# Probabilities of four sequences transposed by VectorE and DRAM, hidden features reordered for longer weight loads, sign of s0 moved into the split of the rows

### What does this kernel compute?

```python
def _conn_dense(kernel_bool, x):
    return x @ jnp.where(kernel_bool, 1.0, -1.0)

def ffn(x, k0, k1, k2, s0, s1, s2):          # k0 256x512, k1 512x512, k2 512x128
    h = jnp.concatenate([x, -x], axis=-1)
    h = jax.nn.relu(s0 * _conn_dense(k0, h)) * 2
    h = jax.nn.relu(s1 * _conn_dense(k1, h)) * 2
    return s2 * _conn_dense(k2, h)

def attn(x, W_qkv, b_qkv, W_vconv):          # x 8x256x128, float32
    q, k, v = jnp.split(x @ W_qkv + b_qkv, 3, axis=-1)
    scores = jnp.einsum('bid,bjd->bij', q, k) / np.sqrt(128)
    A = jax.nn.softmax(jnp.where(tril, scores, -jnp.inf), axis=-1)
    C = w0 * v_prev + w1 * v + w2 * v_next   # the three columns of W_vconv
    out = jnp.einsum('bij,bjc->bic', A, C)
    return out - diag(A)[:, :, None] * (w2 * v_next)

x = x + 0.5 * ffn(layernorm(x), ...)
x = x + attn(layernorm(x), ...)
x = x + 0.5 * ffn(layernorm(x), ...)
```

### What was edited?

- The exponentials of sequences 3, 4, 5 and 6 (the entries `(3, b)` of `TURNED`) are no longer transposed by TensorE and copied by ScalarE. VectorE transposes 32x32 blocks, four stores per sequence move them in DRAM, and one load writes `prob_t`.
- ffn1 of sequence 3 leaves `TURNED`: TensorE transposes its rows.
- In the nine feed-forward jobs that stay turned the normalised rows are written with the 32-column blocks of both row tiles side by side, so that a store moves runs of 64 elements instead of 32. The factor `XN_SCALE` goes into the variance, ScalarE only copies, and the low part is a subtraction on GpSimd instead of VectorE (`split_lo_turned`).
- Hidden features are ordered `(p c)` instead of `(c p)`: k1 and k2 are loaded in longer runs, and the steps that make w0 and w1 read with a stride of four bytes.
- For rows that TensorE transposes, the sign of s0 is part of the scale of the split, and layer 1 uses `w0_diff` directly; the signed `w0` is for turned jobs alone.
- Counters of the turned transfers are five semaphores in rotation. `WARM_UP` is 10 instead of 12, and one warm-up matmul is added later. All engines' orders of steps are changed; two stretches of TensorE's order are shown.

```diff
@@ -14,7 +14,7 @@
 P = 128
 LN_EPS = 1e-5
 MASKED = -1e30
-WARM_UP = 12
+WARM_UP = 10
 
 
 
@@ -37,7 +37,10 @@
 SCALAR_FFN = [(1, 4), (1, 5), (1, 6), (1, 7)] + [(2, b) for b in range(8)]
 
 
-TURNED = [(1, 3), (1, 4), (1, 5), (1, 6), (1, 7), (2, 0), (2, 1), (2, 2), (2, 3), (2, 4)]
+
+TURNED = [(1, 4), (1, 5), (1, 6), (1, 7), (2, 0), (2, 1), (3, 3), (3, 4), (2, 2), (2, 3), (3, 5), (3, 6), (2, 4)]
+
+TURN_SEMS = 5
 
 
 def macaron_kernel(nc, x, w_qkv, attn_cols, k0, k1, k2, scalars, out):
...
         xn = copies("xn", [P, T, D], F32, FFN_COPIES)
-        turned, xt_rows = copies("turned", [P, T, D], F32, FFN_COPIES), copies("xt_rows", [P, S], F32, FFN_COPIES)
-        turned_blocks = nc.dram_tensor("turned_blocks", [len(TURNED), P, T, P // 32, 32], F32, kind="Internal").ap()
+
+
+        turned, xt_rows = copies("turned", [P, Q, T, R], F32, FFN_COPIES), copies("xt_rows", [P, Q, T, R], F32, FFN_COPIES)
...
+        prob_turned = copies("prob_turned", [P, 3, Q, R], F32, ATTN_COPIES)
...
         def turn_number(job):
 
-            layer = 1 if job[3] < B else 2
+            layer = 0 if job[0] >= FFN_SLOTS else 1 if job[3] < B else 2
             return TURNED.index((layer, job[2])) if (layer, job[2]) in TURNED else None
 
         def turns_before(job):
 
-            slot, n = job[0], job[1]
-            before = [i for i in range(n) if FFN_JOBS[slot][i] in TURNED]
-            return len(before), sum((n - i) % (FFN_COPIES // FFN_SLOTS) == 0 for i in before)
+            if job[0] >= FFN_SLOTS:
+                return sum((0, b) in TURNED for b in range(job[2] % ATTN_SLOTS, job[2], ATTN_SLOTS))
+            return sum(j in TURNED for j in FFN_JOBS[job[0]][:job[1]])
+
+        def prob_turn(b):
+
+            return TURNED.index((3, b)) if (3, b) in TURNED else None
+
+        def prob_transposes(job):
+
+            return sum(prob_turn(b) is None for b in range(job[2] % ATTN_SLOTS, job[2], ATTN_SLOTS))
+
+        def wait_turned(engine, i, parts):
+
+            engine.wait_ge(blocks_moved[i % TURN_SEMS], 16 * (5 * (i // TURN_SEMS) + parts))
+
+        def by_blocks(rows):
+
+            return rows.rearrange("p q t r -> p t q r")
+
+        def normalised(job, dst, t):
+
+
+            if job[0] >= FFN_SLOTS or turn_number(job) is None:
+                return dst[:, t], x_sb[:, job[2], t]
+            return (dst[:].rearrange("p t (b j) -> p (t b j)", j=R).rearrange("p (b t j) -> p t b j", t=T, j=R)[:, t],
+                    x_sb[:, job[2], t].rearrange("p (b j) -> p b j", j=R))
+
+        def rows_ready(job):
+            k = job[0]
+            return turned_xn_ready[k] if k < FFN_SLOTS and turn_number(job) is not None else xn_ready[k]
...
             def keep_blocks(job):
 
-                c, i = ffn_copy(job), turn_number(job)
+                i = turn_number(job)
                 sp.wait_ge(turn_done, i + 1)
-                for q in range(P // 32):
-                    sp.dma_start(turned_blocks[i, :, :, q].rearrange("(b r) t j -> r t b j", r=32),
-                                 turned[c][32 * q:32 * q + 32].rearrange("r t (b j) -> r t b j", j=32)).then_inc(blocks_moved[c], 16)
+                if i >= TURN_SEMS:
+                    sp.wait_ge(blocks_moved[i % TURN_SEMS], 80 * (i // TURN_SEMS))
+                for q in range(Q):
+                    part = slice(R * q, R * q + R)
+                    if job[0] < FFN_SLOTS:
+                        dst = turned_blocks[i, :, q].rearrange("(b r) k -> r b k", r=R)
+                        src = turned[ffn_copy(job)][part].rearrange("r b t j -> r b (t j)")
+                    else:
+                        dst = turned_blocks[i].rearrange("(b r) q k -> r b (q k)", r=R).rearrange("r b (t q j) -> q r t b j", t=T, j=R)[q]
+                        src = xa_turned[attn_copy(job)][part]
+                    sp.dma_start(dst, src).then_inc(blocks_moved[i % TURN_SEMS], 16)
 
             def load_turned(job):
-                c, i = ffn_copy(job), turn_number(job)
-                sp.wait_ge(blocks_moved[c], 80 * turns_before(job)[1] + 64)
-                sp.dma_start(xt_rows[c][:], turned_blocks[i].rearrange("p t q j -> p (t q j)")).then_inc(blocks_moved[c], 16)
+                i, n = turn_number(job), job[1]
+                wait_turned(sp, i, 4)
+                if job[0] < FFN_SLOTS:
+                    dst = xt_rows[ffn_copy(job)][:].rearrange("p q t r -> p (q t r)")
+                else:
+                    dst = xt_attn[attn_copy(job)][:]
+                    if n >= ATTN_COPIES // ATTN_SLOTS:
+
+                        sp.wait_ge(scores_done[job[0] - FFN_SLOTS], n - ATTN_COPIES // ATTN_SLOTS + 1)
+                sp.dma_start(dst, turned_blocks[i].rearrange("p q k -> p (q k)")).then_inc(blocks_moved[i % TURN_SEMS], 16)
+
+            def keep_probs(job):
+                i = prob_turn(job[2])
+                sp.wait_ge(turn_done, i + 1)
+                if i >= TURN_SEMS:
+                    sp.wait_ge(blocks_moved[i % TURN_SEMS], 80 * (i // TURN_SEMS))
+                for q in range(Q):
+                    sp.dma_start(turned_probs[job[2], :, :, q].rearrange("(b r) m j -> r m b j", r=R),
+                                 prob_turned[attn_copy(job)][R * q:R * q + R]).then_inc(blocks_moved[i % TURN_SEMS], 16)
+
+            def load_probs(job):
+                i, n = prob_turn(job[2]), job[1]
+                wait_turned(sp, i, 4)
+                if n >= ATTN_COPIES // ATTN_SLOTS:
+
+                    sp.wait_ge(attn_out_done[job[0] - FFN_SLOTS], n - ATTN_COPIES // ATTN_SLOTS + 1)
+                sp.dma_start(prob_t[attn_copy(job)][:].rearrange("p m j -> p (m j)"),
+                             turned_probs[job[2]].rearrange("p m q j -> p (m q j)")).then_inc(blocks_moved[i % TURN_SEMS], 16)
...
             load_x(0)
             load_x(1)
             sp.dma_start(k0_u8[:], k0.rearrange("(c p) f -> p c f", p=P)).then_inc(k0_loaded, 16)
-            sp.dma_start(k1_u8[:], k1.rearrange("(c p) f -> p c f", p=P)).then_inc(k1_loaded, 16)
+            sp.dma_start(k1_u8[:], k1.rearrange("(p c) f -> p c f", p=P)).then_inc(k1_loaded, 16)
             load_x(2)
             sp.dma_start(wqkv[:], w_qkv.rearrange("p (c d) -> p c d", c=3)).then_inc(wqkv_loaded, 16)
             load_x(3)
             sp.wait_ge(consts_step, 3)
...
-            def rstd(job):
+            def variance(job):
+
                 k, n, _, i = job
                 pool.wait_ge(mv_done[k], T * (n + 1))
-                nc.gpsimd.tensor_tensor(ln_var[:, i], ln_mv[:, i, :, 1], eps[:], ALU.add).then_inc(var_done, 1)
+                if k < FFN_SLOTS and turn_number(job) is not None:
+                    nc.gpsimd.tensor_scalar(ln_var[:, i], ln_mv[:, i, :, 1], XN_SCALE ** -2, LN_EPS * XN_SCALE ** -2,
+                                            ALU.mult, ALU.add).then_inc(var_done, 1)
+                else:
+                    nc.gpsimd.tensor_tensor(ln_var[:, i], ln_mv[:, i, :, 1], eps[:], ALU.add).then_inc(var_done, 1)
+
+            def rstd(job):
+                k, _, _, i = job
+                variance(job)
                 pool.wait_ge(var_done, next(var_count))
                 nc.gpsimd.tensor_tensor(ln_rstd[:, i], ln_var[:, i], neg_half[:], ALU.pow).then_inc(rstd_done[k], 1)
 
...
+            def split_lo_turned(job):
+                s, n, c = job[0], job[1], ffn_copy(job)
+                pool.wait_ge(xt_hi_ready[s], n + 1)
+                nc.gpsimd.tensor_tensor(xt_lo[c][:].rearrange("p (t q r) -> p t q r", t=T, r=R), by_blocks(xt_rows[c][:]),
+                                        xt_hi[c][:].rearrange("p (t q r) -> p t q r", t=T, r=R), ALU.subtract).then_inc(turned_lo_ready[s], 1)
...
-                nc.gpsimd.tensor_scalar(w1[:, j], k1_u8[:, j], w1_mul[:], w1_add[:], ALU.mult, ALU.add).then_inc(w1_ready[j], 1)
+                nc.gpsimd.tensor_scalar(w1[:, j].rearrange("p (m f) -> p m f", m=FB), k1_u8[:, j].rearrange("p (f m) -> p m f", m=FB), w1_mul[:], w1_add[:], ALU.mult, ALU.add).then_inc(w1_ready[j], 1)
...
             rstd(ffn1(0))
             rstd(ffn1(1))
+            make_w1_block(2)
             make_w1_block(3)
-            make_w1_block(2)
+            rstd(ffn1(2))
+            make_w1_block(1)
+            rstd(ffn1(3))
+            make_w2()
+            rstd_shift(ffn1(4))
             negate_tap()
-            rstd(ffn1(2))
-            rstd(ffn1(3))
-            rstd_shift(ffn1(4))
             rstd_shift(ffn1(5))
-            make_w2()
             rstd_shift(ffn1(6))
             rstd_shift(attn(0))
+            split_lo_turned(ffn1(4))
             rstd_shift(ffn1(7))
             rstd_shift(attn(1))
+            split_lo_turned(ffn1(6))
+            split_lo_turned(ffn1(5))
             rstd_shift(attn(2))
...
             rstd_shift(ffn2(0))
             add_diagonal(attn(1))
+            split_lo_turned(ffn1(7))
             rstd_shift(attn(4))
+            rstd_shift(ffn2(1))
             conv_values(attn(2))
-            rstd_shift(ffn2(1))
```

(187 more changed lines are left out.)

441 lines of the change are left out of this document (221 added, 220 removed).

### What did one profiled run look like?

One profiled execution on the slowest core, in us unless ns is written; L12 is line 12 of the kernel. 1 busy time (PEld: TensorE's weight loads), 2 busy tenths in 40 slices (PEclk: granted clock), 3 DMA queues, 4 the chain that ended last, 5 costly groups with the idle time before them and its releaser, 6 DMA issues.

```text
span 119.9 us, 3078 instructions
## 1 busy us (share of the span) xinstructions
PE 115.3 (96%) x1101; PEld 101.5 (85%) x1101; DVE 97.2 (81%) x317; ACT 79.1 (66%) x194; POOL 71.9 (60%) x157
## 2 busy tenths in 40 slices
PE   6989999999999999999999999999999999999990
PEld 2358899999889988989998989998989998988990
DVE  1989998986998979987997899879986974577651
ACT  4079696869595984879767696759675818554110
POOL 4673464444489999999978989944976954000000
PEclk9999999999999999999999999999999999999999
DMA  2990222234435013133234434033270000000044
GB/s 87 208 277 1 33 66 41 66 48 112 125 76 137 22 44 87 50 72 102 42 93 136 104 49 101 11 93 98 33 218 9 0 3 0 5 0 0 0 140 128
DMA packets 24936, 8.74 MB, mean 73 GB/s; under 512 B 12488, under 2 KB 24920, under 8 KB 24920
## 3 DMA queue, kind: packets, MB, share of 16 engines
q1 hardware_dynamic: 24104, 8.47, 27.9%
q10 hardware_dynamic: 816, 0.07, 0.5%
HBM read 5.12 MB, written 3.42 MB: 71 GB/s over the span
## 4 chain that ended last, share of the span: by engine, by line
PE 91%; DMA 4%; SPq 2%; DVE 0%; issue 0%
PE ps_ffn L1026 19%; PE ps_ffn L1027 19%; PE ps_ffn L1037 5%; PE ps_ffn L1038 5%; PE ps_attn L1098 5%; PE ps_ffn L1014 5%; PE ps_ffn L1013 5%; PE ps_attn L1027 4%; PE ps_attn L1026 4%; DMA wqkv<-in_w_qkv 4%; PE ps_attn L1065 3%; PE ps_attn L1074 3%; PE ps_attn L1082 3%; PE ps_attn L1089 2%; PE ps_attn L1081 1%; PE ps_attn L998 1%
## 5 line engine op out<-in xcount | busy, mean ns | idle before, releaser
L1026 PE MATMUL ps_ffn<-h_hi,w 128*128 128x256 f16 x208 | 46.8, 273 | 0.0
L1027 PE MATMUL ps_ffn<-h_lo,w 128*128 128x256 f16 x208 | 46.8, 273 | 0.0
L466 ACT ACTIVATE h_hi<-ps_ffn 128x512 f16<-128x512 f32 x26 | 15.4, 597 | 11.8 <-PE ps_ffn L1027 11.7
L1027 PEld LDWEIGHTS ps_ffn<-h_lo,w 128*128 128x128 f16 x208 | 20.4, 98 | 3.0
L1026 PEld LDWEIGHTS ps_ffn<-h_hi,w 128*128 128x128 f16 x208 | 20.4, 98 | 2.5 <-ACT w L516 0.2
L734 DVE SCALAR_TENSOR_TENSOR h_lo<-ps_ffn,h_hi 128x512 f16<-128x512 f32 x26 | 17.4, 679 | 2.0 <-ACT h_hi L466 1.9
L727 DVE SCALAR_TENSOR_TENSOR h_lo<-ps_ffn,h_hi 128x512 f16<-128x512 f32 x26 | 17.3, 676 | 1.5 <-ACT h_hi L460 1.4
L460 ACT ACTIVATE h_hi<-ps_ffn 128x512 f16<-128x512 f32 x26 | 15.3, 597 | 2.7 <-PE ps_ffn L1014 2.5
L349 POOL TENSOR_TENSOR ln_rstd<-ln_var,neg_half 128x2 f32<-128x2 f32 x20 | 14.1, 703 | 1.7
L345 POOL TENSOR_TENSOR ln_var<-ln_mv,eps 128x2 f32<-128x2 f32 x20 | 4.2, 211 | 17.3 <-DVE ln_mv L702 17.3
L699 DVE BATCH_NORM_STATS2 ln_stats<-x_sb 128x6 f32<-128x128 f32 x48 | 11.4, 279 | 2.1 <-DMA x_sb<-in_x 1.9
(11 more groups left out here) (110 smaller groups left out, 263.2 us busy)
## 6 DMA issues: line engine op xcount, KB each, us to landing
turned_blocks<-turned SPq DMA_DIRECT2D x40, 32.0 KB, 2.0
xt_rows<-turned_blocks SPq DMA_DIRECT2D x10, 128.0 KB, 2.2
neighbours<-v_rows SPq DMA_DIRECT2D x8, 128.0 KB, 2.2
v_above<-neighbours SPq DMA_DIRECT2D x8, 128.0 KB, 2.2
v_below<-neighbours SPq DMA_DIRECT2D x8, 128.0 KB, 2.5
out_y<-x_sb SPq DMA_DIRECT2D x8, 128.0 KB, 2.3
x_sb<-in_x SPq DMA_DIRECT2D x1, 512.0 KB, 5.7
x_sb<-in_x SPq DMA_DIRECT2D x2, 128.0 KB, 2.2
```

The costliest lines, as they stand in the source:

```text
L466: nc.scalar.activation(h2_hi[c][:, HALF * half:HALF * half + HALF], ps_ffn[s][:, half], ACT.Relu).then_inc(h2_hi_ready[s], 1)
L1026: nc.tensor.matmul(dst, w, h1_hi[c][:, j], start=(j == 0), stop=False)
L1027: last = nc.tensor.matmul(dst, w, h1_lo[c][:, j], start=False, stop=(j == FB - 1))
```

### How long did it take before?

| | before |
|---|---|
| time, median of 3 runs (range) | 121.57 us (121.22 to 122.63) |
| profiled execution: its time, and its span | 121.73 us, 119.9 us |
| TensorE (PE) busy | 115.3 us, 96% of the span |
| VectorE (DVE) busy | 97.2 us, 81% |
| ScalarE (ACT) busy | 79.1 us, 66% |
| GpSimd (POOL) busy | 71.9 us, 60% |
| DMA | 24936 packets, 8.74 MB; 12488 packets under 512 B |
| chain that ended last | PE 91%, DMA 4%, SyncE's sequencer 2% |

### What was expected?

The prediction took TensorE, full from 10 us, to bound the kernel: 121.57 - 1.31 (probability transposes) + 0.22 (ffn1 rows of sequence 3) - 0.28 (head) = 120.2 us, range 119.0 to 122.2.

### Faster or slower?

Run time went down by 0.69%.

| | before | changed |
|---|---|---|
| time, median of 20 runs each | 121.94 us | 121.38 us |
| ratio to before, 95% interval | | 0.9931 [0.9908, 0.9953] |
| profiled execution: its time, and its span | 121.73 us, 119.9 us | 120.72 us, 118.5 us |

The kernel became 0.7% faster, 0.84 us by the ratio (0.57 to 1.12 by its interval); the forecast was 1.37 us, or 1.1%. The ratio leaves out executions more than 1.5% above the fastest of their kernel (six of the 20 of the changed kernel, one of the 20 of the kernel before), the medians do not. The unaltered changed kernel was timed twice more, beside the experiments: 0.994 [0.9915, 0.9966] and 0.9899 [0.986, 0.9938].

The account below looks back on a forecast made before the run.

Parts of the forecast that it names:

- the 0.28 us that the head was to give: First 10 us: sign of s0 off the path, longer k1 runs, two fewer warm-up matmuls; estimated 0.2 to 0.3 us.
- the silent one: Unstated in the prediction: its sum from 121.57 to 120.2 us has no term for time outside the recorded span.
- TensorE's work sets the time: TensorE, full from 10 us: four transpose groups go, 1.31 us; two row transposes return, 0.22 us; net 1.1 us less.
- GpSimd would keep up: GpSimd gains nine subtractions, 0.75 us each, about 6.8 us; full mid-kernel, room from 90 us, delay within later steps' slack.
- The turned probabilities would have time to arrive: Sequences 3 to 6: roughly 11 to 13 us of TensorE work between the scores and the product that needs them.
- The stretch would shrink by the transposes alone: From 10 us on TensorE's stretches are full, so only transposes count: 1.31 us go, 0.22 us come back.
- My own remark that VectorE waits for rows there: In the head VectorE still waits for rows from DRAM and keeps its order, so only 0.2 to 0.3 us was estimated.

### Why the gain was right in kind and too small in size

The forecast was a gain of 1.37 us; measured were 0.84 us, with an interval that ends at 1.12. The main cause of the gain is work taken from TensorE. The step that failed is the 0.28 us that the head was to give, and with it the silent one that nothing outside the engines' recorded span would move.

**TensorE's work sets the time: right, and it is the cause of the gain.** The change takes twelve 128x128 transposes of probabilities from TensorE and gives it two of rows back. TensorE is full from 10 us to its last matmul, so the net ten transposes were priced at 0.109 us each, 1.09 us. With twelve unused transposes put into the changed kernel, and nothing waiting for them, the stretch from the first layer 2 matmul to the last matmul grew from 105.07 to 106.39 us, by 1.32 us, and the time rose from 0.993 to 0.999 of before. With the probabilities back on TensorE the time was 1.002 of before. That TensorE's work went down is therefore the main cause of the measured gain. The relief of ScalarE (79.1 to 77.1 us) and VectorE (97.2 to 95.4 us) was still there with the unused transposes, and the time was that of before.

The price must be read as the distance between starts. The Trainium skill, page "TensorE: Matmul & The Clock Gate", Part 4, says that a 128x128 transpose takes about 275 ns in a kernel's context. The records agree on the length of one (272 to 274 ns). Twelve at that figure would be 3.3 us by estimate, and they cost 1.32 us.

**GpSimd would keep up: right.** It took nine low-part subtractions from VectorE, forecast at 0.75 us each and 6.8 us in all; they took 0.678 us each and 6.1 us in all, and the middle of the kernel had room for the part that fell there (9.45 of 10 us busy from 50 to 60 us). The waits of TensorE and of its weight loads in the changed kernel name GpSimd nowhere.

**The turned probabilities would have time to arrive: right, but with little to spare.** Forecast were 11 to 13 us between the scores of sequences 3 to 6 and their products; they are 12.1 to 14.3 us in the changed kernel's profile. The load of sequence 5 lands 0.45 us before its product starts, and 0.5 to 1.5 us before in four more profiles. Once, in the kernel with the features in the old order, it came too late: TensorE stood 1.04 us, and the stretch from the first layer 2 matmul to the last one was 106.45 us instead of 105.07. Executions of the changed kernel had spans up to 121.5 us, those of the kernel before none above 121.1 in the 63 whose spans are recorded; whether late loads are behind the longest was not shown.

**The stretch would shrink by the transposes alone: too small.** It shrank by 1.38 us, from 106.45 to 105.07. The other 0.3 us is a wait that the kernel before had in the product of probabilities and values of sequence 7: the six matmuls held the chain for 0.94 us instead of 0.67, behind 0.04 us of issue, because GpSimd's weighted values came late. The window from 80 to 90 us showed TensorE busy 9.96 of 10 us, so I read it as full. A record of 0.27 us covers the 0.11 us to the next start and 0.16 us more, so a short wait leaves no gap in the busy time; the chain of waits shows it. The changed kernel takes sequence 7 after sequence 6, at 94.42 us instead of 87.98. That this order closed the wait is read from the two traces; it was not tried alone.

**The head would give 0.2 to 0.3 us: wrong, and this is the step that failed.** In the profiles it gave nothing: from the start of the moments of sequence 2 (VectorE's means and variances) to the first layer 2 matmul it took 3.23 us before and 3.28 us in the changed kernel. Moving the sign of s0 out of the weights freed the first layer 1 from a wait for ScalarE (0.22 us before), but it then waited for VectorE's low part (0.28 us), whose two steps had become longer: with the scale read from SBUF instead of a number ScalarE's step took 0.47 us instead of 0.38 and VectorE's 0.48 instead of 0.42. With the sign put back the kernel was at 0.9912 of before. With features, sign, TensorE's order and warm-up all put back it was at 0.9913, beside 0.9899 for the changed kernel. These times do not resolve a quarter of a microsecond; what speaks against the term is the profiles.

What sets the end of the head is not the same in the two kernels. Before, the load of w_qkv landed at 8.03 us, TensorE's transposes of it had waited 0.19 us for it, and TensorE was busy from there on. The change took that load off the path and put VectorE on it: the rows of sequences 2 and 3 land at 7.37 us, VectorE takes their moments and only then writes the low part of sequence 1, for which TensorE stands 0.46 us. One path went, and another of the same length stood behind it. In all eight profiles with the new order of steps the chain passes through these moments, and the first layer 2 matmul starts 3.22 to 3.28 us behind their start. That start waited for the rows in five of them, for k0 in one, and in two for other steps ahead (the load of the scalars, the ten warm-up matmuls). With these rows loaded after w_qkv it moved to 8.45 us, layer 2 to 11.73 us, and the time was 0.65 us above that of the unaltered kernel. In the two profiles with the old head the chain does not pass through the moments, so that the distance is 3.23 and 3.17 us there too is a coincidence as far as these traces show. My own remark that VectorE waits for rows there should have made the term zero.

The Trainium skill, page "Perfetto Trace Analysis", section "DMA Optimizations", says that larger transfers use the memory better and that small ones carry an overhead each. k1's runs went from 512 to 2048 bytes; its load landed 4.2 us after its issue in both kernels, and the rows behind it 4.5 and 4.6 us. In this head no run shows a gain from it.

**The sum.** Forecast: 1.31 less 0.22 for TensorE, 0.28 for the head, 1.37 us in all. Read from the profiles: 1.38 us in the stretch, 0.05 us lost in the steps of the head, 1.33 us. Measured: 0.84 us, and 0.73 and 1.23 us when repeated. So 0.1 to 0.6 us does not arrive, and it varies.

A good part of it is time outside the recorded span, which the sum put at no change without a reason. It is 1.75 to 1.94 us in all 63 executions of the kernel before that were run beside the experiments, 1.81 on average. In the changed kernel it is 1.75 to 3.15 us in the first 20 executions (2.18 on average in those that the ratio uses), 1.75 to 2.64 in the second set (2.07) and 1.78 to 1.91 in the third (1.83). That is 0.37 us of the missing 0.53 in the first set, an estimate, as the spans of the kernel before were not recorded there. Inside the span the changed kernel gained 0.92 us in the second set and 1.22 in the third, on average. What the time outside is, no trace shows. The new head is not its source: with the old one put back it was 1.78 to 3.02 us. Nor are the DRAM transfers alone: the two kernels with twelve more transposes, one of which has them, had none of it (1.75 to 1.93 in 24 executions).

Two more pieces vary inside the span. The moments of sequence 2 began at 7.40 to 8.04 us in four profiles (the unaltered kernel three times and its near copy with the sign back); the kernel before has one profile, at 7.23, so it is open whether its loads are steadier. And the end of the span lies 2.7 to 3.6 us behind the last matmul in the ten profiles, 3.0 us in the kernel before, 2.8 in the changed one, and 3.5 and 2.7 when that was profiled twice more. Why is open.

### What carries over to other kernels?

Where one engine is full to the end, price what is taken from it by the distance between starts in the chain of waits, and look in that chain for pieces longer than their like before calling a stretch full: here a window at 99.6% hid 0.3 us. In a head, a wait taken away is worth only what the next path leaves: follow the chain, and then the step that would be last without it. Steps that are done before the load that ends the head has landed are worth nothing. A profile of one execution shows one draw of the landing times (the moments of sequence 2 began anywhere from 7.23 to 8.04 us with the same order of loads), so a gain in a head of less than half a microsecond is to be compared over several. And compare the time outside the span of both kernels: here it took back 0.37 us of the gain, then 0.26, then 0.03.

### What did the runs show of the hardware?

- One small operand read from SBUF instead of a number in the instruction cost ScalarE 0.09 us (381 to 474 ns) and VectorE 0.05 to 0.06 us (413 to 476 ns for 128x256 from PSUM).
- The low-part subtraction of 128x256 with both inputs in SBUF took VectorE 584 ns on average, from 416 to 928; with one in PSUM 413 to 422 ns. GpSimd does it in 678 ns with both in SBUF, from 669 to 723. What lengthened VectorE's longest was not looked into.
- Reading bytes with a stride of four cost nothing to speak of: VectorE's difference of k0 took 691 to 694 ns with it and 658, 691 and 694 in three kernels without; one of GpSimd's blocks of w1 took 767 to 812 ns with it and 768 to 811 without.
- A load of 192 KB of turned probabilities lands after 2.4 to 3.6 us in the changed kernel; in one execution of the study it took 4.06 us, was issued 1.06 us later behind a store that held SyncE's queue for 2.22 us, and TensorE stood for it. Turned probabilities had 12 to 14 us between their scores and their use, and that was not always enough.
